# Moving one stream's first cross-attention keys and values to the start of the other stream's scan, with new issue orders

## The chip, the cores and the metric

The program runs on the eight cores of one Trainium2 chip. Every core runs the same program on four of the 32 batches, with no exchange between cores. The metric is the device time of the slowest core in microseconds (us); lower is better. A core has TensorE (PE, with its weight loads shown as PEld), VectorE (DVE), ScalarE (ACT), GpSimd (POOL) and SyncE (SP), each with its own instruction queue executed in order; the queues meet only at semaphores.

## The reference

Two decoder layers of width 128 on x (32 batches of 64 rows). Each layer is x + mixer(LN(x)), x + cross-attention(LN(x)), x + experts(LN(x)).

```python
# layer 0
combined = x @ in_proj_w; u, x_gate = split(combined)
u = silu(conv3(u) + conv_b)
delta, b, c = split(u @ x_proj_w); delta = softplus(delta @ dt_proj_w + dt_proj_b)
h = exp(delta_t * a) * h + delta_t * b_t * u_t ; y_t = h @ c_t        # the scan, 16 states
y = (y + u * D_param) * silu(x_gate) @ out_proj_w
q = x @ Wq * 64**-0.5; k, v = split(ctx @ Wkv)                         # 16 heads of 64
x = x + softmax(mask(q @ k.T)) @ v @ Wo + bo
x = x + mixture of 8 experts (256 hidden, silu(gate) * up, best two)
# layer 1: causal self-attention with rotary, 16 heads of 8; cross-attention to ctx; 8 experts of 512, relu, best two
```

The change concerns `k, v = split(ctx @ Wkv)` of the first cross-attention. It depends on the context alone, not on x.

## The kernel before, in words

A core's 256 rows are two streams, t = 0 and t = 1, of 128 rows each. `program(t)` lists the steps of a stream in their own order; `run` (on each engine) takes from the two lists alternately as many steps as `TURNS[engine]` says, so the interleaving is written out by hand for every engine. A step name stands for one function per engine that has work in it. In each function the waits stand ahead of the work.

The steps that matter here:

- `steps` (L498 on PE, L787 on ACT, L981 on DVE): projections of delta, b and c, and the softplus of delta.
- `spread` (L545, PE): rows of b (PSUM bank 3 of the stream) and c (bank 1) broadcast to 128 partitions, for two scan steps at once. `decay` (L770, ACT): four exponentials for one of eight scan steps. `copy_c` (L804, ACT): c rows out of PSUM. `scan` (L963, DVE): the product into bank 2 (L970), then the scan (L978). `weigh` (L902, POOL): state times c (L911). `add` (L563, PE): the two products are summed into bank 0 with an identity matrix. The two streams share the ring of three states and decays, so stream 1's scan follows stream 0's.
- `keys0` (L513 on PE, L762 on ACT): two halves of four key products of 128x128 each (an f32 product shows as two MATMUL records), copied to `KT`. `values_c` (L524, L766): two halves, one 512-column product each, copied to `V0`. Both are written to the banks that `context_bank(j)` names (L399), 3 for half 0 and 1 for half 1 of the stream.
- `gate_y`, `mix`, `stats`, `norm`: end of the mixer, residual, LayerNorm (reciprocal root on POOL, L892; transpose on PE, L455; copy to `xT` on ACT, L760).
- `queries0`, `scores0`, `max0`, `shift0`, `sum0`, `probs`, `values0`, `out0`: the first cross-attention. `context` prepares the second. `up`, `act`, `down`, `route`, `gates`, `expert_bias`: experts. `act` and `down` have DVE work (L1131, L1134; L1160). `project1`, `rotate`, `scores1`, `max1`, `values1`, `scale_out`, `turn_out`, `out1`, `queries_x`: attentions of layer 1.

PSUM has eight banks, of which bank i of stream t is 4t + i. `steps` of stream 1 uses bank 7, its bank 3. The input projection leaves stream-independent results in 2, 3 and 6; 6 holds the gate, which ACT reads and then signals `gate_ready`.

`WARM` gives a number of products on a zero tile (`warm`, 512 columns, bf16) that PE computes into a free bank ahead of a step. They keep PE occupied and nothing reads them.

In the order before, stream 0's keys follow its last scan step, and its values follow `gate_y`. Stream 1's keys stand between `add` 6 and `add` 7 of its scan, and its values come after `gate_y` of stream 1, one behind `gate_y` and one behind the first `down` of stream 0's experts.

Of the kernel before, what the change touches and what calls it, by code (L numbers as in the profile page):

```python
# [23 lines left out]
P = 128  # L24
# [6 lines left out]
HP = HEADS // 2  # L31
# [16 lines left out]
STEPS = N // PAIR  # L48
# [97 lines left out]
def scan(t):  # L146
    steps = [("spread", t, 0)]
    for s in range(STEPS):
        steps += [("decay", t, s)]
        if s % 2 == 0:  # L150
            steps.append(("copy_c", t, s // 2))
            if s // 2 + 1 < STEPS // 2:
                steps.append(("spread", t, s // 2 + 1))
        steps += [("scan", t, s), ("weigh", t, s)]
        if s == STEPS - 1:
            steps += [("keys0", t, 0), ("keys0", t, 1)]
        steps.append(("add", t, s))
        if t == 0 and s == STEPS // 2:
            steps.append(("masks", t))
    return steps  # L160
# [7 lines left out]
def program(t):  # L168

    steps = []  # L170
    steps += [("steps", t)] + scan(t) + [("gate_y", t), ("values_c", t, 0), ("values_c", t, 1), ("mix", t), ("stats", t, 1), ("norm", t, 1)]
    steps += [("queries0", t, 0), ("queries0", t, 1), ("scores0", t, 0), ("scores0", t, 1)]
    steps += [("max0", t, 0), ("shift0", t, 0), ("max0", t, 1), ("shift0", t, 1), ("sum0", t, 0), ("sum0", t, 1)]
    steps += [("probs", t, 0, 0), ("probs", t, 0, 1), ("values0", t, 0), ("values0", t, 1), ("out0", t, 0), ("out0", t, 1), ("context", t, 0), ("context", t, 1)]
    steps += [("stats", t, 2), ("norm", t, 2)] + experts(t, 0) + [("stats", t, 3), ("norm", t, 3)]
    steps += [("project1", t), ("rotate", t, 1), ("rotate", t, 0)] + attention(t, 1) + [("queries_x", t)] + attention(t, 2) + experts(t, 1)
    return steps
# [2 lines left out]

TURNS = {
    "tensor": (
# [4 lines left out]
    "scalar": (  # L187
# [3 lines left out]
    "gpsimd": (  # L191
        10, 2, 2, 4, 2, 2, 2, 4, 2, 4, 2, 1, 2, 5),
    "vector": (
        10, 1, 4, 2, 7, 6, 5, 1, 1, 1, 1, 2, 6, 4, 1, 1, 2, 2, 9, 4, 2, 1, 2, 4, 1, 3, 2, 1,
        1, 4, 2, 5, 1, 2, 1, 1, 1, 2, 1, 2, 3, 1, 3, 2, 1, 1, 4, 2, 2, 1, 2, 3, 1, 4, 1, 13,
        1, 1, 1, 1),
}


# [1 line left out]


WARM = {
    ("gate_y", 0): 2,
    ("norm", 1, 2): 1,
    ("norm", 1, 3): 3,
    ("out1", 1, 2): 1,
    ("probs", 0, 0, 0): 4,
    ("queries0", 0, 0): 4,
    ("scores1", 0, 1, 0): 3,  # L210
    ("scores1", 1, 1, 0): 6,
    ("turn_out", 0, 2): 1,
    ("values0", 0, 0): 3,
}
WARM_START, WARM_CONV = 9, 0
WARM_COLUMNS = 512
# [17 lines left out]
def build(nc, a, out):  # L234

    with ExitStack() as ctx:
        def sb(name, shape, dt=F32):
            return ctx.enter_context(nc.sbuf_tensor(name, shape, dt))
# [4 lines left out]
        def signals(names):  # L243
            return [signal(n) for n in names.split()]
# [13 lines left out]
        for pack_name, parts in PACKS.items():  # L258
            if pack_name not in FRONT:
                packs[pack_name] = sb(f"pack_{pack_name}", [P, sum(n for _, n in parts)])  # L260
            at = 0
# [14 lines left out]
        w_q0, w_kv0 = w["w_q0"], w["w_kv0"]  # L276
# [11 lines left out]
        stats = sb("stats", [P, NP, 6])  # L288
# [3 lines left out]
        xT, ctxT = sb("xT", [P, T]), sb("ctxT", [P, T])  # L292
# [23 lines left out]
        QT, KT = (sb(n, [P, HP, T]) for n in ("QT", "KT"))  # L316

        OT0 = early.rearrange("p k c t -> p (k c t)").rearrange("p (h t) -> p h t", h=HP)
        V0 = sb("V0", [P, NP, HP * P])
# [34 lines left out]
        inproj_done, conv_mid, conv_done, u_ready, gate_ready = signals("inproj_done conv_mid conv_done u_ready gate_ready")  # L354
# [8 lines left out]
        kv0_done, kv0_ready = by_stream("kv0_done kv0_ready")  # L363
# [19 lines left out]
        def at(t, i, n=512):  # L383
            return ps[:, BANKS * t + i, 0:n]
# [7 lines left out]
        def cols(t):  # L392
            return slice(t * P, (t + 1) * P)
# [2 lines left out]
        def norm_bank(l):  # L396
            return {1: 0, 2: 3}.get(l, 1)

        def context_bank(j):  # L399
            return (3, 1)[j]  # L400

# [37 lines left out]
        def _(pe):  # L439
            def mm(out_ap, lhsT, rhs, start=True, stop=True):  # L440
                return pe.matmul(out_ap, lhsT, rhs, start=start, stop=stop)  # L441
# [71 lines left out]
            def keys0(t, j):  # L513
                if j == 0:
                    pe.wait_ge(loaded["keys0"], 32)
                    pe.wait_ge(ctxT_ready, 1)
                    pe.wait_ge(bu_done[t], STEPS)
                else:
                    pe.wait_ge(c_copied[t], STEPS // 2)
                for i, h in enumerate(pairs(j)):  # L520
                    ins = mm(at(t, context_bank(j))[:, i * P:(i + 1) * P], w_kv0[:, h * P:(h + 1) * P], ctxT[:, cols(t)])
                ins.then_inc(kv0_done[t], 1)

            def values_of_context(t, j):  # L524
                pe.wait_ge(kv0_ready[t], j + 1)
                mm(at(t, context_bank(j)), ctxT[:, cols(t)], w_kv0[:, HP * P + j * 512:HP * P + (j + 1) * 512]).then_inc(kv0_done[t], 1)

            def project_values(b, src, w_qkv, batches):
                w_v = w_qkv[:, 2 * D:].rearrange("p (h e d) -> p e h d", e=2, d=HD)
# [15 lines left out]
            def spread(t, g):  # L545
                if g == 0:
                    pe.wait_ge(split_ready[t], 1)
                if g == 0 and t == 1:
                    pe.wait_ge(delta_ready[t], 1)
                if g >= 1:  # L550
                    pe.wait_ge(bu_done[t], 2 * g)
                for i in range(2 * PAIR):
                    n = 2 * PAIR * g + i
                    ins = mm(at(t, 3)[:, i * P:(i + 1) * P], sel[:, n:n + 1].to_broadcast([96, P]), bc_split[:, cols(t)])
                ins.then_inc(b_spread[t], 1)
                if g >= 1:
                    pe.wait_ge(c_copied[t], g)
                for i in range(2 * PAIR):
                    n = N + 2 * PAIR * g + i
                    ins = mm(at(t, 1)[:, i * P:(i + 1) * P], sel[:, n:n + 1].to_broadcast([96, P]), bc_split[:, cols(t)])  # L560
                ins.then_inc(c_spread[t], 1)
# [195 lines left out]
        def _(act):  # L757
# [3 lines left out]

            def copy_keys0(t, j):  # L762
                act.wait_ge(kv0_done[t], j + 1)
                act.copy(KT[:, j * HP // 2:(j + 1) * HP // 2, cols(t)], at(t, context_bank(j)).rearrange("p (h i) -> p h i", i=P)).then_inc(kv0_ready[t], 1)

            def copy_values0(t, j):  # L766
                act.wait_ge(kv0_done[t], 3 + j)
                act.copy(V0[:, t, j * 512:(j + 1) * 512], at(t, context_bank(j))).then_inc(kv0_ready[t], 1)

            def decays(t, s):  # L770

# [491 lines left out]
```

## Time and profile before

| what | us |
|---|---|
| three runs before: median (lowest, highest) | 175.43 (175.31, 175.84) |
| the profiled execution | 175.26 |
| span of its slowest core (6), first to last instruction | 173.5 |
| spans of the eight cores | 167.8 to 173.5 |
| PE busy on core 6 | 153.3 (88%) |
| DVE busy | 122.5 (71%) |
| ACT busy | 75.5 (44%) |
| POOL busy | 38.1 (22%) |

Busy time counts overlapping pipelined instructions once. A busy PE is an engine that had something in it, not one at its peak. The granted clock column of a view is a share of 2.4 GHz; 0.5 is 1.2 GHz. In a timeline row the first number is the start in us from the start of the core's span, the second the length in us, then engine, line, operation, output<-inputs, sizes and count; brackets hold the idle time just before it and what ended it. Rows with one count can merge several instructions.

### The profile page before, as it was taken

How to read it: one execution, taken by the hardware profiler on the slowest of the kernel's cores; microseconds unless marked ns; L12 is line 12 of the kernel's file. 1: busy time of each engine (PE TensorE's matmuls, PEld its weight loads, DVE VectorE, ACT ScalarE, POOL GpSimd, SP SyncE). 2: the span in 40 equal slices, each digit the busy share in tenths (PEclk: the TensorE clock that was granted, in tenths of full speed). 3: DMA queues.
4: the chain of work that ended last, by engine and by line, in shares of the span. 5: the costliest groups of instructions: out<-in, count | busy, mean ns of one | idle time of the engine just before them, and what ended most of it. 6: DMA issues, size and time to landing. Idle time of an engine off the chain costs nothing.

```text
span 173.5 us, 3615 instructions; the slowest of 8 cores (167.8 to 173.5 us)
## 1 busy us (share of the span) xinstructions
PE 153.3 (88%) x1385; PEld 123.3 (71%) x1385; DVE 122.5 (71%) x335; ACT 75.5 (44%) x202; POOL 38.1 (22%) x54
## 2 busy tenths in 40 slices
PE   7798189878998989999998799999799999989994
PEld 2376066666584878888997399777449769878994
DVE  0445799987789995777967967787696767447552
ACT  2145896526839883343451044324018235333320
POOL 5200066450437684010405000200300100000000
PEclk9999858999999999999999969999999999999999
DMA  6899999990000000000000000000000000000001
GB/s 157 222 284 400 329 317 390 342 325 18 0 4 0 4 2 0 4 0 0 4 2 0 4 0 0 4 0 2 4 2 0 4 0 0 4 0 0 0 4 30
DMA packets 2195, 12.40 MB, mean 72 GB/s; under 512 B 377, under 2 KB 1026, under 8 KB 1666
## 3 DMA queue, kind: packets, MB, share of 16 engines
q1 hardware_dynamic: 1744, 11.71, 20.4%
q10 hardware_dynamic: 434, 0.47, 0.9%
q8 instruction: 11, 0.18, 0.5%
q14 instruction: 6, 0.05, 0.1%
HBM read 12.04 MB, written 0.13 MB: 70 GB/s over the span
## 4 chain that ended last, share of the span: by engine, by line
PE 46%; issue 20%; DVE 10%; POOL 4%; ACT 0%; POOLq 0%; DVEq 0%
PE ps L441 43%; DVE swept L978 2%; PE ps L609 2%; POOL rstd L892 2%; POOL scores L915 1%; PE ps L455 1%; DVE xn L961 1%; DVE ps L970 1%; DVE row_max L1043 1%; DVE scores L1046 1%; POOL swept L911 1%; DVE V L1024 1%; DVE late L1067 1%; DVE stats L954 1%; POOL x_res L900 0%
## 5 line engine op out<-in xcount | busy, mean ns | idle before, releaser
L441 PE MATMUL ps<-xT,pack_moe 128*128 128x128 f32 x256 | 35.9, 286 | 0.4 <-ACT xT L760 0.4
L441 PEld LDWEIGHTS ps<-xT,pack_moe 128*128 128x128 f32 x256 | 32.6, 199 | 3.1 <-issue 2.9
L911 POOL TENSOR_TENSOR swept<-swept,c_copy 128x512 f32<-128x512 f32 x16 | 20.3, 1269 | 28.5 <-DVE swept L978 28.5
L892 POOL TENSOR_TENSOR rstd<-var_eps,half 128x1 f32<-128x1 f32 x12 | 6.6, 549 | 69.0 <-DVE var_eps L956 69.0
L978 DVE TENSOR_TENSOR_SCAN swept<-decay,ps 128x512 f32<-128x512 f32 x16 | 19.5, 1220 | 2.5 <-ACT decay L782 0.8
L441 PE MATMUL ps<-swept,ident 128*128 128x256 f32 x64 | 18.5, 426 | 3.0 <-POOL swept L911 3.0
L782 ACT ACTIVATE decay<-late,pack_mamba 128x128 f32<-128x128 f32 x64 | 20.1, 393 | 2.3 <-DVE late L1001 2.3
L1160 DVE SCALAR_TENSOR_TENSOR x_res<-ps,gate,x_res 128x128 f32<-128x128 f32 x32 | 11.1, 348 | 11.4 <-PE ps L441 10.7
L441 PEld LDWEIGHTS ps<-swept,ident 128*128 128x128 f32 x64 | 12.1, 208 | 6.3 <-POOL swept L911 5.0
L441 PE MATMUL ps<-pack_moe,pack_front 128*128 128x128 f32 x96 | 14.0, 282 | 0.2
L441 PE MATMUL ps<-pack_moe,swept 128*128 128x128 f32 x96 | 13.9, 281 | 0.0
L760 ACT COPY xT<-ps 128x128 f32<-128x128 f32 x12 | 3.2, 267 | 23.2 <-PE ps L455 23.2
L820 ACT ACTIVATE scores<-scores 128x512 f32<-128x512 f32 x12 | 7.6, 630 | 12.8 <-DVE scores L1086 7.8
L441 PE MATMUL ps<-warm 128*128 128x512 bf16 x37 | 11.7, 441 | 1.2 <-DVE warm L1169 1.2
L441 PEld LDWEIGHTS ps<-pack_moe,pack_front 128*128 128x128 f32 x96 | 12.0, 191 | 0.8 <-issue 0.5
L441 PEld LDWEIGHTS ps<-pack_moe,swept 128*128 128x128 f32 x96 | 12.0, 191 | 0.8 <-issue 0.5
L970 DVE TENSOR_TENSOR ps<-late,ps 128x512 f32<-128x512 f32 x16 | 11.1, 693 | 0.8
L441 PE MATMUL ps<-bc_split,sel 96*128 96x128 bf16 x64 | 5.6, 239 | 5.4 <-DVE ps L970 4.7
L441 PEld LDWEIGHTS ps<-bc_split,sel 96*128 96x128 bf16 x64 | 4.5, 109 | 6.7 <-DVE ps L970 4.9
L824 ACT COPY probsT<-ps 128x512 f32<-128x512 f32 x12 | 7.0, 582 | 5.0 <-PE ps L609 4.9
L851 ACT ACTIVATE gated<-ps 128x256 f32<-128x256 f32 x16 | 6.1, 384 | 6.5 <-PE ps L441 6.5
L609 PE MATMUL ps<-ident,scores 128*128 128x128 f32 x48 | 7.3, 275 | 0.6 <-POOL scores L915 0.6
(160 smaller groups left out, 259.6 us busy)
## 6 DMA issues: line engine op xcount, KB each, us to landing
pack_moe<-in_moe SPq DMA_DIRECT2D x1, 4120.0 KB, 34.4
pack_moe<-in_moe SPq DMA_DIRECT2D x1, 3076.0 KB, 23.0
pack_attn<-in_attn SPq DMA_DIRECT2D x1, 1088.0 KB, 13.7
pack_keys<-in_keys SPq DMA_DIRECT2D x1, 1024.0 KB, 9.3
pack_attn<-in_attn SPq DMA_DIRECT2D x1, 514.0 KB, 24.5
pack_front<-in_steps SPq DMA_DIRECT2D x1, 512.0 KB, 5.7
pack_attnx<-in_attnx SPq DMA_DIRECT2D x1, 385.0 KB, 14.1
pack_shape<-in_shape SPq DMA_DIRECT2D x1, 326.0 KB, 11.5
```

Source lines behind the costliest of these rows:

```text
L441: return pe.matmul(out_ap, lhsT, rhs, start=start, stop=stop)
L609: ins = pe.transpose(at(t, probs_bank(k) + j)[:, i * P:(i + 1) * P], scores[:, t, h * P:(h + 1) * P], ident)
L760: act.copy(xT[:, cols(t)], at(t, norm_bank(l), P)).then_inc(xT_ready[t], 1)
L782: ins = act.activation(decay[:, s % RING, i, c, :], delta[:, c, cols(t)], ACT.Exp, scale=a_neg[:, c, n:n + 1])
L820: act.activation(rows_of(t, j), rows_of(t, j), ACT.Exp).then_inc(exp_done[t], 1)
L824: act.copy(probsT[:, t, j * HP // 2:(j + 1) * HP // 2].rearrange("p h q -> p (h q)"), at(t, probs_bank(k) + j)).then_inc(pT_ready[t], 1)
L851: act.activation(gated[:, t, e % RING, :], at(t, e % RING, C0 * P), ACT.Tanh, scale=0.5).then_inc(tanh_done[t], 1)
L892: pool.tensor_tensor(rstd[:, t:t + 1], var_eps[:, t:t + 1], half[:, t:t + 1], ALU.pow).then_inc(rstd_ready[t], 1)
L911: pool.tensor_tensor(weighed[:, s % RING], state[:, s % RING], c_rows, ALU.mult).then_inc(hc_done[t], 1)
L970: dve.tensor_tensor(at(t, 2).rearrange("p (i c t) -> p i c t", i=PAIR, c=NC), du[:, :, cols(t)].unsqueeze(1).to_broadcast([P, PAIR, NC, P] ...
L978: dve.tensor_tensor_scan(state[:, s % RING].rearrange("p i c t -> p (i c t)"), decay[:, s % RING].rearrange("p i c t -> p (i c t)"), at(t, 2),
L1160: dve.scalar_tensor_tensor(x_res[:, t, :], at(t, 3, D), gate[:, t, e:e + 1], x_res[:, t, :], ALU.mult, ALU.add).then_inc(acc_done[t], 1)
```

## The change

1. For stream 1, `keys0` and `values_c` are now the first four steps of its program, ahead of `steps`. For stream 0 they stay where they were.
2. Stream 1's context banks become 2 and 1 of its four (PSUM 6 and 5) in place of 3 and 1.
3. Waits: on PE, `keys0` of stream 1 waits for `gate_ready` (bank 6 read) in place of that stream's last scan products and last `copy_c`; `spread` 0 of stream 1 also waits for all four context copies (`kv0_ready` of 4). The wait for the key weights, the mask and `ctxT` stays.
4. `TURNS` is new on all four engines, and `WARM` goes from 28 products to 14.

```diff
-        if s == STEPS - 1:
+        if t == 0 and s == STEPS - 1:
             steps += [("keys0", t, 0), ("keys0", t, 1)]
 ...
-    steps += [("steps", t)] + scan(t) + [("gate_y", t), ("values_c", t, 0), ("values_c", t, 1), ("mix", t), ("stats", t, 1), ("norm", t, 1)]
+    if t == 1:
+        steps += [(name, t, j) for name in ("keys0", "values_c") for j in range(2)]
+    steps += [("steps", t)] + scan(t) + [("gate_y", t)]
+    if t == 0:
+        steps += [("values_c", t, 0), ("values_c", t, 1)]
+    steps += [("mix", t), ("stats", t, 1), ("norm", t, 1)]
 ...
 WARM = {
-    ("gate_y", 0): 2,
-    ("norm", 1, 2): 1,
-    ("norm", 1, 3): 3,
-    ("out1", 1, 2): 1,
-    ("probs", 0, 0, 0): 4,
-    ("queries0", 0, 0): 4,
+    ("norm", 1, 3): 1,
+    ("probs", 0, 0, 0): 2,
+    ("queries0", 0, 0): 3,
     ("scores1", 0, 1, 0): 3,
-    ("scores1", 1, 1, 0): 6,
-    ("turn_out", 0, 2): 1,
-    ("values0", 0, 0): 3,
+    ("scores1", 1, 1, 0): 3,
+    ("turn_out", 0, 2): 2,
 }
 ...
-        def context_bank(j):
-            return (3, 1)[j]
+        def context_bank(t, j):
+            return ((3, 1), (2, 1))[t][j]
 ...
                 if j == 0:
                     pe.wait_ge(loaded["keys0"], 32)
                     pe.wait_ge(ctxT_ready, 1)
+                if t == 1:
+                    pe.wait_ge(gate_ready, 1)
+                elif j == 0:
                     pe.wait_ge(bu_done[t], STEPS)
                 else:
                     pe.wait_ge(c_copied[t], STEPS // 2)
 ...
                 if g == 0 and t == 1:
                     pe.wait_ge(delta_ready[t], 1)
+                    pe.wait_ge(kv0_ready[t], 4)
```

The rest of the diff passes `t` to `context_bank` and holds the new `TURNS`. Written out, these are the orders that they give (a step is name, stream, further indices), where they differ most:

```
PE before:  steps 0 | spread 0 0 | spread 0 1 | add 0 0 | add 0 1 | spread 0 2 | add 0 2 | add 0 3 | steps 1 | spread 0 3 | add 0 4
PE after:   steps 0 | spread 0 0 | keys0 1 0 | spread 0 1 | add 0 0 | keys0 1 1 | add 0 1 | spread 0 2 | add 0 2 | values_c 1 0
            | add 0 3 | values_c 1 1 | spread 0 3 | steps 1 | add 0 4
PE before:  add 1 6 | keys0 1 0 | keys0 1 1 | norm 0 2 | add 1 7 | up 0 0 0 | route 0 0 | gate_y 1 | values_c 1 0 | up 0 0 1 | up 0 0 2
            | down 0 0 0 | values_c 1 1 | norm 1 1 | up 0 0 3 | queries0 1 0 | down 0 0 1 | queries0 1 1 | scores0 1 0
PE after:   add 1 6 | add 1 7 | norm 0 2 | up 0 0 0 | route 0 0 | gate_y 1 | up 0 0 1 | up 0 0 2
            | down 0 0 0 | norm 1 1 | up 0 0 3 | queries0 1 0 | queries0 1 1 | down 0 0 1 | scores0 1 0
PE before:  down 1 0 6 | values1 0 2 1 | down 1 0 7 | turn_out 0 2 | out1 0 2 | norm 1 3 | project1 1
PE after:   down 1 0 6 | values1 0 2 0 | down 1 0 7 | values1 0 2 1 | turn_out 0 2 | norm 1 3 | out1 0 2 | project1 1
ACT before: decay 0 3 | decay 0 4 | copy_c 0 2 | decay 0 5 | decay 0 6 | steps 1 | copy_c 0 3 | decay 0 7 | keys0 0 0
ACT after:  decay 0 3 | keys0 1 0 | keys0 1 1 | decay 0 4 | values_c 1 0 | copy_c 0 2 | decay 0 5 | decay 0 6 | copy_c 0 3
            | values_c 1 1 | decay 0 7 | steps 1 | keys0 0 0
DVE before: route 0 0 | mix 1 | act 0 0 0 | stats 1 1 | norm 1 1      ...   scale_out 0 2 | down 1 0 7 | stats 1 3 | out1 0 2 | norm 1 3
DVE after:  route 0 0 | mix 1 | stats 1 1 | act 0 0 0 | norm 1 1      ...   down 1 0 7 | stats 1 3 | scale_out 0 2 | norm 1 3 | out1 0 2
```

Apart from these, a few neighbours change places: on ACT queries of stream 0 go ahead of `decay` 1 2, and on ACT and PE some expert steps pass attention steps; on DVE two expert steps of stream 0 move later within the last 15 us; on POOL `norm` steps that add a bias move by one place. No DMA is moved, on any queue.

## Rows read from the trace of the kernel before

**Rows 1.** The page, parts 1 and 2: busy shares, then tenths in 40 slices.
```profile
PE 153.3 (88%) x1385; PEld 123.3 (71%) x1385; DVE 122.5 (71%) x335; ACT 75.5 (44%) x202; POOL 38.1 (22%) x54
PE   7798189878998989999998799999799999989994
DVE  0445799987789995777967967787696767447552
```

**Rows 2.** Busy time by stretch on core 6; ends with clock, DMA share, GB/s.
```profile
17.80:22.40 4.60, 0.00 (x0) 0.00 (x0) 3.48 (x7) 3.78 (x13) 0.63 (x1) 0.82 0.99 332
22.40:27.00 4.60, 4.52 (x17) 3.33 (x18) 4.30 (x6) 3.71 (x12) 3.10 (x3) 0.50 0.98 334
45.00:66.00 21.00, 19.63 (x243) 15.54 (x242) 19.35 (x26) 15.21 (x39) 12.35 (x12) 1.00 0.01 2
69.00:93.00 24.00, 23.82 (x290) 21.16 (x289) 17.85 (x57) 9.43 (x21) 3.84 (x6) 1.00 0.01 2
```

**Rows 3.** Span and mean granted clock of three of the eight cores.
```profile
core 0: 170.2 us, clock 0.970
core 5: 173.1 us, clock 0.970
core 6: 173.5 us, clock 0.970
```

**Rows 4.** Instructions on tile pack_keys: ns min/median/max, then first and last start.
```profile
L441 PE MATMUL ps<-ctxT,pack_keys x32: 272/275/275, 37.8 to 67.9; 128*128 128x128 f32 x32
L441 PE MATMUL ps<-pack_keys,ctxT x8: 592/593/595, 42.3 to 74.5; 128*128 128x512 f32 x8
```

**Rows 5.** DMA issues: size and time from issue to landing.
```profile
pack_keys<-in_keys SPq DMA_DIRECT2D x1, 1024.0 KB, 9.3
```

**Rows 6.** Timeline of core 6 in stream 0's scan, 17.9 to 36.6 us.
```profile
17.92 0.35 ACT L797 COPY ctxT<-ps 128x256 f32<-128x256 f32 x1
22.48 1.03 PE L441 MATMUL ps<-bc_split,sel 96*128 96x128 bf16 x8 [4.69 <-DVE ps L970]
23.31 3.85 PE L441 MATMUL ps<-swept,ident 128*128 128x256 f32 x8
...
27.69 1.08 PE L441 MATMUL ps<-swept,ident 128*128 128x256 f32 x4
...
27.88 0.70 DVE L970 TENSOR_TENSOR ps<-late,ps 128x512 f32<-128x512 f32 x1
27.89 0.59 ACT L811 COPY c_copy<-ps 128x512 f32<-128x512 f32 x1 [1.41 <-PE ps L441]
28.37 2.44 ACT L782 ACTIVATE decay<-late,pack_mamba 128x128 f32<-128x128 f32 x8
...
32.07 1.22 DVE L978 TENSOR_TENSOR_SCAN swept<-decay,ps 128x512 f32<-128x512 f32 x1
```

**Rows 7.** Timeline of core 6 where stream 0's experts begin, 65.7 to 75.1 us.
```profile
65.69 1.27 POOL L911 TENSOR_TENSOR swept<-swept,c_copy 128x512 f32<-128x512 f32 x1 [0.52 <-DVE swept L978]
...
66.20 1.95 PE L441 MATMUL ps<-ctxT,pack_keys 128*128 128x128 f32 x16
...
69.25 1.05 PE L441 MATMUL ps<-xT,pack_moe 128*128 128x128 f32 x8
...
70.99 1.02 PE L441 MATMUL ps<-pack_keys,ctxT 128*128 128x512 f32 x2
...
71.85 1.95 PE L441 MATMUL ps<-xT,pack_moe 128*128 128x128 f32 x16
...
74.08 1.02 PE L441 MATMUL ps<-pack_keys,ctxT 128*128 128x512 f32 x2
...
74.94 0.27 PE L455 MATMUL ps<-ident,xn 128*128 128x128 f32 x1
```

**Rows 8.** PE's timeline between layers: core 6, then the same work on core 0.
```profile
99.27 2.08 PE L441 MATMUL ps<-xT,pack_moe 128*128 128x128 f32 x8
103.41 1.06 PE L441 MATMUL ps<-xT,pack_moe 128*128 128x128 f32 x8
...
97.57 1.16 PE L441 MATMUL ps<-xT,pack_moe 128*128 128x128 f32 x8
100.12 1.06 PE L441 MATMUL ps<-xT,pack_moe 128*128 128x128 f32 x8
```

**Rows 9.** Timeline of core 6 ahead of stream 1's self-attention.
```profile
124.61 0.61 DVE L1067 SCALAR_TENSOR_TENSOR late<-ps,pack_attn,pack_shape 128x128 f32<-128x128 f32 x2 [0.94 <-PE ps L441]
125.33 1.47 PE L441 MATMUL ps<-warm 128*128 128x512 bf16 x6
127.17 0.39 PE L441 MATMUL ps<-turn 128*128 128x256 bf16 x2 [0.37 <-DVE q L1071]
```

More of the change, by code:

```diff
@@ L182 @@
     "tensor": (
[4 rows of a table removed]
[4 rows of a table added]
     "scalar": (
[3 rows of a table removed]
[3 rows of a table added]
     "gpsimd": (
-        10, 2, 2, 4, 2, 2, 2, 4, 2, 4, 2, 1, 2, 5),
+        9, 1, 1, 1, 2, 4, 2, 2, 2, 4, 2, 4, 2, 2, 1, 1, 1, 3),
     "vector": (
-        10, 1, 4, 2, 7, 6, 5, 1, 1, 1, 1, 2, 6, 4, 1, 1, 2, 2, 9, 4, 2, 1, 2, 4, 1, 3, 2, 1,
-        1, 4, 2, 5, 1, 2, 1, 1, 1, 2, 1, 2, 3, 1, 3, 2, 1, 1, 4, 2, 2, 1, 2, 3, 1, 4, 1, 13,
-        1, 1, 1, 1),
+        10, 1, 4, 2, 7, 6, 5, 1, 1, 2, 1, 1, 6, 4, 1, 1, 2, 2, 9, 4, 2, 1, 2, 4, 1, 3, 2, 1,
+        1, 4, 2, 7, 1, 1, 2, 2, 1, 2, 3, 1, 3, 2, 1, 1, 4, 2, 2, 1, 2, 12, 1, 2, 1, 6, 1, 1,
+        1, 1),
 }
 WARM = {
-    ("gate_y", 0): 2,
-    ("norm", 1, 2): 1,
-    ("norm", 1, 3): 3,
-    ("out1", 1, 2): 1,
-    ("probs", 0, 0, 0): 4,
-    ("queries0", 0, 0): 4,
+    ("norm", 1, 3): 1,
+    ("probs", 0, 0, 0): 2,
+    ("queries0", 0, 0): 3,
     ("scores1", 0, 1, 0): 3,
-    ("scores1", 1, 1, 0): 6,
-    ("turn_out", 0, 2): 1,
-    ("values0", 0, 0): 3,
+    ("scores1", 1, 1, 0): 3,
+    ("turn_out", 0, 2): 2,
 }
@@ L520, in keys0 @@
                 for i, h in enumerate(pairs(j)):
-                    ins = mm(at(t, context_bank(j))[:, i * P:(i + 1) * P], w_kv0[:, h * P:(h + 1) * P], ctxT[:, cols(t)])
+                    ins = mm(at(t, context_bank(t, j))[:, i * P:(i + 1) * P], w_kv0[:, h * P:(h + 1) * P], ctxT[:, cols(t)])
                 ins.then_inc(kv0_done[t], 1)
@@ L525, in values_of_context @@
                 pe.wait_ge(kv0_ready[t], j + 1)
-                mm(at(t, context_bank(j)), ctxT[:, cols(t)], w_kv0[:, HP * P + j * 512:HP * P + (j + 1) * 512]).then_inc(kv0_done[t], 1)
+                mm(at(t, context_bank(t, j)), ctxT[:, cols(t)], w_kv0[:, HP * P + j * 512:HP * P + (j + 1) * 512]).then_inc(kv0_done[t], 1)
             def project_values(b, src, w_qkv, batches):
@@ L763, in copy_keys0 @@
                 act.wait_ge(kv0_done[t], j + 1)
-                act.copy(KT[:, j * HP // 2:(j + 1) * HP // 2, cols(t)], at(t, context_bank(j)).rearrange("p (h i) -> p h i", i=P)).then_inc(kv0_ready[t], 1)
+                act.copy(KT[:, j * HP // 2:(j + 1) * HP // 2, cols(t)], at(t, context_bank(t, j)).rearrange("p (h i) -> p h i", i=P)).then_inc(kv0_ready[t], 1)
             def copy_values0(t, j):
                 act.wait_ge(kv0_done[t], 3 + j)
-                act.copy(V0[:, t, j * 512:(j + 1) * 512], at(t, context_bank(j))).then_inc(kv0_ready[t], 1)
+                act.copy(V0[:, t, j * 512:(j + 1) * 512], at(t, context_bank(t, j))).then_inc(kv0_ready[t], 1)
             def decays(t, s):
```

14 rows, old and new, of the table TURNS are left out of this document.

## The prediction, made before the changed kernel had run

> **What bounds the kernel now.** I read the page's busy shares first, then the slices, then a table of busy time by stretch, and only then timelines. PE is in use for 88% of the span, DVE for 71% [rows 1], but the averages mix stages. In the slices and the stretches the reader should see three regimes [rows 1, 2]. From about 18 to 66 us the two scans run and DVE is the pace: it is in use for 4.30 of 4.60 us at 22 to 27 and for 19.35 of 21.00 at 45 to 66. Each of the eight steps of a scan costs a product and a scan on it. PE has holes there, the largest being 4.69 us ahead of 22.48 [rows 6]. From 69 to 93 us PE is the pace, with 23.82 of 24.00 us in use, and every product taken out of there should shorten the kernel. At 97 and 124 to 127 us both streams are between attentions and short chains DVE-PE bound them.
>
> The slowest core sets the time, and cores 5 and 6 stand out from core 0 by about 3 us [rows 3]. So I read core 6.
>
> **What is moved.** Stream 1's keys are eight key products, 16 of the 32 records of 0.27 us, and two values products, 4 of the 8 records of 0.59 [rows 4]. Back to back on PE, 16 key records last 1.95 us and two value records take 0.86 from their start to the next product (70.99 to 71.85, and again 74.08 to 74.94) [rows 7]. That is 1.95 + 2 x 0.86 = 3.67 us of PE and four ACT copies of about 0.59 (the c_copy row of the same size) [rows 6]. Nothing is added to DVE, POOL or a DMA queue. The keys' weights are asked for at the start and land 9.3 us later [rows 5], while `ctxT` is ready at 17.92 + 0.35 = 18.27; the first half can start then, in the hole. The new wait on the gate is met long before, since all of the mixer's first activations precede the scan. The new wait for four copies ahead of stream 1's first `spread` costs nothing either: ACT has done the fourth before `decay` 7 of stream 0, and behind it on PE stand only `gate_y` and what follows.
>
> **What it costs early.** The first key half (0.98 us) is free in the hole of 4.69 us. The second half now stands between `add` 0 and `add` 1, ahead of `spread` 2, and it matters at which clock PE works. The granted clock was 0.50 from 22.4 to 27.0, and there eight `add` records took 3.85 us against 1.08 for four at the full clock [rows 2, 6]. At half clock the second key half costs about 1.95. Counting on from 22.48 with half clock to 27: `spread` 1 and `add` 0 to about 24.9, keys to 26.8, `add` 1 to 27.8, `spread` 2 to 28.3 for its b rows, where DVE's product wanted them at 27.88 [rows 6]: 0.4 late. ACT is the second path. It has the two key copies ahead of `decay` 4 and then waits for `values_c` 0 on PE, which stands behind `add` 2, and behind that wait are queued `copy_c` 2 and `decay` 5 and 6. `add` 2 begins at about 28.3, the values at 29.3, their copy at 30.35 (1.05 after their start, as the 70.99 row and the copy at 72.05 give), `copy_c` 2 at 30.8, `decay` 5 at 31.3 to 32.6. The scan that needs it began at 32.07 [rows 6]. So about **0.6 us is lost**. If the clock is at half from 20.2 already when the keys run, it is 0.9; with one more half-clock half-us on each of the two paths, 1.25. If the clock stays full, `spread` 1 ends at 23.1, `add` 0 at 24.2, keys at 25.2 and all is in time: the loss is 0. Less than nothing is excluded, since DVE is the pace and gets nothing sooner. I take 0.6, nearest to the clock that the row shows. What ACT does later, stream 1's softplus behind `decay` 7, has slack: it used to end at 33.8 and DVE asks for it only about 6 us later.
>
> From there to 66 us DVE passes the delay on. Against it, the warm products ahead of `queries0` go from 4 to 3. They cover the wait for `xT`; 0.24 us each (1.47 for six [rows 9]) and the ACT copies lead me to 0.2 us sooner for the scores, bounds 0 and 0.3. The three ahead of `values0` and two ahead of `probs` lie beside DVE work in that stretch: nothing.
>
> **What it brings in the middle.** At 66.20 the keys filled a wait for POOL's last `weigh`, which ended at 66.96 [rows 7]; behind them `add` 7 came only at 68.38. Now it runs at 67.0 and frees `gate_y` 1 on DVE, while `up` 0 waits for the stream's `norm`, at 69.0 against 69.25: 0.25 us. Then two values products go, 1.72 us. PE being the pace until 93, the whole 1.97 is the upper bound. The first `down` needs DVE's `act`, though, which is now behind `stats` 1: with route done at 71.1, mix to 71.4, stats to 72.1, act to 72.95, `down` begins at 73.0 where it began at 73.64. PE idles for about 0.5 to 0.7. The transpose of stream 1 comes at 73.6 for 74.94, so **1.25 us is gained** and is kept as long as PE is busy. The lower bound is 0.4, if stream 1's attention chain does not move up.
>
> **What the rest brings.** At 98 us the one warm product ahead of `norm` goes: 0.2 us, bounds 0 and 0.2. Near 120 us DVE takes `down` 7 and `stats` 3 of stream 1 ahead of stream 0's `scale_out`, and PE the transpose ahead of `out1`. That brings the transpose about 0.7 sooner, but stream 0's `stats` 5 now lands between it and `rotate`, which begins at 124.3 for 124.61 [rows 9]: 0.35 us, bounds 0 and 0.7. The swaps among the last expert steps change no sum on PE, which has the work to the end: 0, with 0.3 to either side. ACT's swaps at 99 us delay an exponential by about 1 us behind which PE still has an `up`: 0.
>
> The **sum** against the profiled execution of 175.26 us (span 173.5, and 1.8 around it): 175.26 + 0.6 - 0.2 - 1.25 - 0.2 - 0.35 = 173.86. The median of the runs is 0.17 above that execution, which gives 174.03. I forecast **174.0 us**. By the bounds the same mechanism gives from 172.3 (no loss, then 0.3, 1.97, 0.2 and 0.7 gained) to 176.3 (1.25 lost, 0.4 gained in the middle and nothing else).
>
> **Clock and the page on it.** The row ahead of the half clock is a PE hole of 4.69 us, and the change puts one us of products in it [rows 2, 6]. The Trainium skill, "TensorE: Matmul & The Clock Gate", section "Why this matters for your kernels", asks for no long idle gaps between bursts of matmuls, or the clock falls back. In favour of the change this would keep the clock where the keys fill the hole. Against it, half of the warm products go. The trace agrees with the rule at 17.8 to 22.4, and what the two readings would make of the time is worked out in the two rivals below.
>
> **Rivals.** (1) The clock holds through the early hole. Then nothing is lost early, and stream 1 gains all of 1.97 in the middle: 175.43 - 0.2 - 1.97 - 0.2 - 0.35 = 172.7. For it speaks that the hole shrinks from 4.7 to about 3.2 us after the keys; against it that 3.2 us without a product remain. Chance 0.17.
>
> (2) The middle gain is hidden: stream 1's attention, not PE, sets when both streams reach 93. Then 0.4 remains of it: 175.43 + 0.6 - 0.2 - 0.4 - 0.2 = 175.2. For it speaks the order of DVE there, with 17.85 of 24.00 us in use [rows 2], against it PE's 23.82. Chance 0.2.
>
> (3) Slower: a trimmed warm place drops the clock in front of a PE-bound stretch. Core 6 shows the price. From the first to the third expert product at 99.27 it needed 4.14 us (to 103.41), and core 0 needed 2.55 from 97.57 to 100.12 [rows 8]: 1.59 us. This followed three warm products and a wait of 1.16 at 97. The place is 125.33: with three warm products in place of six PE is idle about 1.1 us there ahead of 127.17, where it is now idle 0.37 [rows 9], which is the pattern of 97. With the early loss at 1.25 and the rest as forecast: 175.43 + 1.25 - 0.2 - 1.25 - 0.2 - 0.35 + 1.6 = 176.3. It decides from the point at which the drop hits the slowest core, 5 or 6; on the others about 2 us of slack hides it. Against it: core 0 had the same pattern at 97 and no drop. Chance 0.18.
>
> **Numbers.** The forecast itself has 0.45. A measurement of this kernel tells about 0.3% from no change, 0.5 us. Faster than 174.9: nearly all of the forecast and (1), 0.6. Within 0.5 us: most of (2) and the forecast's edge, 0.2. Slower than 175.95: (3) and a little of the rest, 0.2. The range for 8 in 10 goes from 172.6 to 176.1.
>
> **What would show it.** Right: keys of stream 1 on PE from about 18.3, scan 5 of stream 0 starting 0.3 to 0.9 later against the scan's start, values' copy on ACT ahead of `copy_c` 2; `up` 1 of stream 0 right behind `gate_y` 1; stream 1's transpose about 1.3 us sooner against the end of the scans, and the first `down` waiting for DVE. Wrong: full clock from 20 to 27 (rival 1), no nearer `rotate` at 93 (rival 2), half clock behind 125 (rival 3). The least sure terms are the 0.6 and the 1.25.

## The result and the profile after

The changed kernel took 174.60 us (median of 17 runs) beside 175.39 for the kernel before on the same chips: a ratio of 0.995 with a 95% interval of 0.9926 to 0.9973. That is faster by 0.5%, or 0.8 us. The forecast was 174.0. Medians take in every execution; ratios, intervals and profiles leave out those in which one die had a lowered clock throughout, but for the profile of a1_changed_again, of which only cores 0 to 3 are used. In a later comparison on another chip, the same kernel had a ratio of 0.999 (0.9955 to 1.0027), so the gain is at the limit of what can be told.

The profiled execution took 174.35 us. The first two parts of its page, which answer to [rows 1]:

```profile
span 172.5 us, 3585 instructions; the slowest of 8 cores (167.2 to 172.5 us)
...
PE 150.6 (87%) x1371; PEld 122.1 (71%) x1371; DVE 121.3 (70%) x335; ACT 75.3 (44%) x202; POOL 38.0 (22%) x54
...
PE   7499469978997996889998799898799999989994
...
DVE  0444797689689997688967988886883767445852
...
PEclk9858957999999999999999999999978999999999
```

The slowest core is now core 4. PEclk has a second dip, at the 29th and 30th slice, where the kernel before has none; on the page of the kernel before, the second dip is at the 24th slice (the fall of core 6 at 99 us).

**The early stretch.** Core 4's timeline, to be laid beside [rows 6]; its first scan starts at 20.86, core 6's before at 20.47:

```profile
18.76 1.13 PE L442 MATMUL ps<-ctxT,pack_keys 128*128 128x128 f32 x8 [0.59 <-issue]
...
22.87 1.03 PE L442 MATMUL ps<-bc_split,sel 96*128 96x128 bf16 x8 [2.98 <-DVE ps L975]
...
23.70 2.02 PE L442 MATMUL ps<-swept,ident 128*128 128x256 f32 x4
...
25.51 1.91 PE L442 MATMUL ps<-ctxT,pack_keys 128*128 128x128 f32 x8
...
27.46 0.59 ACT L769 COPY KT<-ps 128x512 f32<-128x512 f32 x1 [1.29 <-PE ps L442]
...
28.86 0.70 DVE L975 TENSOR_TENSOR ps<-late,ps 128x512 f32<-128x512 f32 x1 [0.70 <-PE ps L442]
...
30.86 0.59 ACT L773 COPY V<-ps 128x512 f32<-128x512 f32 x1 [1.64 <-PE ps L442]
...
31.29 0.69 DVE L975 TENSOR_TENSOR ps<-late,ps 128x512 f32<-128x512 f32 x1
...
33.23 1.22 DVE L983 TENSOR_TENSOR_SCAN swept<-decay,ps 128x512 f32<-128x512 f32 x1 [1.25 <-ACT decay L787]
```

The first key half runs in the hole, the second at half clock in 1.91 us for the 1.13 of the first. DVE then waits 0.70 for b rows, ACT waits 1.64 for the values, and the sixth scan waits 1.25 for its decay. It starts 33.23 - 20.86 = 12.37 us after the first, before 32.07 - 20.47 = 11.60.

Of the two paths only ACT's counts. DVE waited 0.70 for the b rows, and still its product for the sixth scan starts 31.29 - 20.86 = 10.43 us after the first scan, before 31.30 - 20.47 = 10.83, because a mask operation ahead of it is 0.98 shorter (last section). Before, on core 6:

```profile
31.30 0.68 DVE L970 TENSOR_TENSOR ps<-late,ps 128x512 f32<-128x512 f32 x1
```

**The middle.** The same core; to be laid beside [rows 7]:

```profile
68.18 1.13 PE L442 MATMUL ps<-swept,ident 128*128 128x256 f32 x4 [0.79 <-POOL swept L916]
...
70.11 1.13 PE L442 MATMUL ps<-xT,pack_moe 128*128 128x128 f32 x8 [0.40 <-issue]
...
71.74 1.95 PE L442 MATMUL ps<-xT,pack_moe 128*128 128x128 f32 x16
...
74.21 0.71 PE L442 MATMUL ps<-pack_moe,pack_front 128*128 128x128 f32 x4 [0.52 <-DVE pack_front L1139]
...
74.76 0.27 PE L456 MATMUL ps<-ident,xn 128*128 128x128 f32 x1
...
93.34 1.13 PE L442 MATMUL ps<-xT,pack_attn 128*128 128x128 f32 x8 [0.45 <-ACT xT L765]
```

Stream 1's transpose stands at 74.76 - 20.86 = 53.90 us after the first scan, before at 74.94 - 20.47 = 54.47. It had been 0.77 late and is 0.57 early: 1.34 gained. The first `down` waits 0.52 for DVE.

**The late fall of the clock.** PE on the same core, to be laid beside [rows 8, 9]:

```profile
122.65 0.82 PE L442 MATMUL ps<-warm 128*128 128x512 bf16 x3
124.62 0.39 PE L442 MATMUL ps<-turn 128*128 128x256 bf16 x2 [1.15 <-DVE q L1076]
...
126.60 1.82 PE L442 MATMUL ps<-xT,pack_moe 128*128 128x128 f32 x8
128.21 0.43 PE L442 MATMUL ps<-pack_moe,xT 128*128 128x8 f32 x2
128.50 2.00 PE L442 MATMUL ps<-xT,pack_moe 128*128 128x128 f32 x8
...
130.78 1.06 PE L442 MATMUL ps<-xT,pack_moe 128*128 128x128 f32 x8
```

From the first to the third group of expert products it is 4.18 us at half clock, as on core 6 before at 99.27. The granted clock of 126.6 to 130.2 us on two cores (columns: stretch; its length; busy us and count of PE, PEld, DVE, ACT, POOL; clock; DMA share; GB/s):

```profile
core 0: us, PE busy (x) PEld busy (x) DVE busy (x) ACT busy (x) POOL busy (x), PEclk, DMA share, GB/s
126.60:130.20 3.60, 3.60 (x21) 3.60 (x21) 2.66 (x14) 2.25 (x7) 0.00 (x0) 0.58 0.00 0
...
core 1: us, PE busy (x) PEld busy (x) DVE busy (x) ACT busy (x) POOL busy (x), PEclk, DMA share, GB/s
126.60:130.20 3.60, 3.50 (x54) 3.20 (x52) 2.03 (x9) 1.90 (x6) 0.00 (x0) 1.00 0.00 0
```

Cores 0, 2, 3 and 4, the four slowest, fell there, and core 5 at the corresponding place, 4 to 5 us earlier, as its first scan began at 16.41 against 20.01 to 20.86. Cores 1, 6 and 7 did not, but had a fall near 64 us.

**A breakdown of every core.** Each core's span splits at the first and the last of its 16 scans. The part ahead of the first scan depends on when inputs land and lasts from 16.2 to 20.9 us in all kernels, so the core that starts last tends to be the slowest. The other two parts tell what a kernel does. This table has them for the profile of every kernel that is named below (us; "fall" is where a stretch of half clock began, counted from the span's start):

| kernel | first to last scan | last scan to end |
|---|---|---|
| before | 43.93; 45.40 with a fall at 35 to 37 (4 cores) | 107.5; 109.1 with a fall at 99 (core 6) |
| changed | 44.48 to 44.86; 44.04 to 44.10 on cores 1, 6, 7 | 106.9 to 107.0 with a fall at 126; 108.7* with one at 122; 106.4 with one at 64 |
| a2_warm6 | 43.94 to 44.83 | 105.3 to 105.4; 106.8 with a fall at 94; 106.4 with one at 63 to 66; 106.6* and 107.0* |
| a3_hole | 43.40 (3 cores), 45.40 to 45.56 (5) | 106.8 with a fall at 97 to 99 (4 cores), 108.4* (1); 108.5* and 108.7* with one at 121 to 124; 106.7* |
| a4_hole_warm6 | 43.52 to 43.64 (3), 45.41 to 45.67 (5) | 105.3; 106.8 with a fall at 97 to 99 (4 cores); 109.9* with one from 97.6 to 104.4 (core 5) |
| b1_values_late | 44.67 to 45.40 | 106.4; 107.5 with a fall at 68 (core 6); 108.1* |
| b2_move_alone | 44.52 to 45.12 | 107.0; 109.1 with a fall at 66 to 68 |
| b3_old_warm | 43.92 to 44.77 | 105.6; 107.2 with a fall at 95 |
| b5_hole_fill | 43.39 to 43.42 | 105.3 to 105.7; 106.4 on one core with a fall at 63 |
| c1_before_fill | 43.94; 45.40 with a fall at 33 to 37 (2 cores) | 107.5; 109.1 with a fall at 99 (3 cores) |
| c3_after_fill | 43.38 to 43.42 | 105.3; 106.9 with a fall at 123 (2 cores) |
| c2_hole_fill_oldwarm | 43.39 to 43.40 | 105.6 |
| c4_fill_6_6 | 43.37 to 43.40 | 105.3 |

The times with a star are long for a reason that has nothing to do with TensorE. From the end of the last DVE operation to the end of the span it is 2.0 us on most cores (2.3 at most), but 3.3 to 3.8 on those with a star, where the output lands late. The wait of the DMA queue for it, on cores 4 and 7 of a2_warm6:

```profile
SPq L237 <- DMA out_x<-x_res: 1.3, 1, 1.3
...
SPq L237 <- DMA out_x<-x_res: 2.9, 1, 2.9
```

With the clock up from the first scan on, the kernel before takes 43.93 + 107.5 = 151.4 us from there (cores 0, 2 and 7 of c1_before_fill). The changed orders take 43.4 + 105.3 = 148.7, read from c3_after_fill, b5_hole_fill and c4_fill_6_6, as no core of the changed kernel itself kept the clock. The change is worth 2.7 us by this. On the slowest cores of the two profiles it was 43.92 + 109.1 = 153.0 before and 44.70 + 106.9 = 151.6 after, 1.4 us; the falls cost 1.6 us in the first and 2.9 in the second.

### The profile page after: what moved, and what is told of

It reads as the page before. It is cut to its first block, busy times and chain, and to the rows that moved or that the text cites. A ratio compares the mean times of both kernels' runs of the same rounds, so it can differ in the third digit from the quotient of the medians.

```text
span 172.5 us, 3585 instructions; the slowest of 8 cores (167.2 to 172.5 us)
## 1 busy us (share of the span) xinstructions
PE 150.6 (87%) x1371; PEld 122.1 (71%) x1371; DVE 121.3 (70%) x335; ACT 75.3 (44%) x202; POOL 38.0 (22%) x54
## 4 chain that ended last, share of the span: by engine, by line
PE 34%; issue 17%; DVE 12%; POOL 1%; ACT 1%; POOLq 0%; DVEq 0%
PE ps L442 32%; DVE swept L983 4%; DVE ps L975 2%; PE ps L614 1%; POOL rstd L897 1%; PE ps L456 1%; DVE stats L959 1%; DVE V L1029 1%; DVE late L1072 1%; DVE xn L966 1%; DVE mean_var L960 1%; DVE var_eps L961 0%; DVE x_res L1165 0%; DVE Kx L1020 0%; POOLq L237 0%
## 5 line engine op out<-in xcount | busy, mean ns | idle before, releaser
L442 PE MATMUL ps<-warm 128*128 128x512 bf16 x23 | 7.5, 451 | 1.2 <-DVE warm L1174 1.2
```

## The experiments

The first four ran on one chip.

**a1_changed_again** is the changed kernel itself.

> The changed kernel unchanged, as the level for the three others on the same chip. Every theory expects 0.992 to 0.998 of the kernel before (174.0 to 175.0 us), PE at half clock on most cores for some 3 us from about 126 us on, and the sixth scan of stream 0 starting 12.4 us after its first (before: 11.6).

Ratio to before 0.9991 (0.9955 to 1.0027). It is the level for the next three. Of its cores 0 to 3, cores 2 and 3 repeat the half clock at 126 and core 0 has it at 123; core 1 fell at 66 instead.

**a2_warm6**: six warm products ahead of stream 1's first scores again.

```diff
-    ("scores1", 1, 1, 0): 3,
+    ("scores1", 1, 1, 0): 6,
```

> The changed kernel with six warm products ahead of scores1 of stream 1 in place of three; the rest untouched. Theory A (the trimmed warm products let the clock fall before the expert products at 126 us, on all the slow cores): the half clock there goes, two up groups and route take about 2.6 us from first to third instead of 4.2, and the kernel is 1.0 to 1.6 us faster than the changed one, near 173.3 us. Rival B (the fall at 126 comes from where the stage falls in time, not from the number of warm products): half clock stays, time within 0.3 us of the changed one.

Ratio 0.9927 (0.9889 to 0.9965), 1.1 us faster than a1 by the two ratios, whose intervals overlap slightly. PE on core 4, the same place:

```profile
122.16 1.47 PE L442 MATMUL ps<-warm 128*128 128x512 bf16 x6
124.13 0.39 PE L442 MATMUL ps<-turn 128*128 128x256 bf16 x2 [0.50 <-DVE q L1076]
...
126.11 1.16 PE L442 MATMUL ps<-xT,pack_moe 128*128 128x128 f32 x8
...
128.66 1.06 PE L442 MATMUL ps<-xT,pack_moe 128*128 128x128 f32 x8
```

2.55 us from first to third group in place of 4.18, and no core fell there. Theory A holds, rival B falls. The later profiles agree: with six products none of 72 cores fell between 120 and 131 us (nine kernels, before and c1 among them); with three it is 12 of 36 (five of the changed kernel, three of the four cores of a1, two each of a3 and c3, none of b1). Three products make the fall possible there, not certain. The slowest core of this profile, core 7, has a last part of 107.0 in place of 105.4. Its last DVE operation starts at 167.91, which is 103.0 us after its last scan as on core 4; what is longer is the output behind it. The clock fell there only at 170.8, after PE's last product.

**a3_hole**: both key halves in PE's hole.

```diff
 PE: spread 0 0 | keys0 1 0
+    | keys0 1 1
     | spread 0 1 | add 0 0
-    | keys0 1 1
     | add 0 1
```

> The changed kernel with the second half of stream 1's keys moved on PE to stand right behind the first half, in PE's hole ahead of the second spread. Theory C (the early loss of 0.77 us comes from where PE does the second key half and the values wait behind it): the sixth scan of stream 0 starts 11.6 to 11.9 us after its first in place of 12.4, and 0.5 to 0.8 us come off the changed kernel. Rival D (the loss is ACT's four copies themselves, wherever PE does the products): still 12.3 to 12.4, no gain.

Ratio 0.996 (0.9907 to 1.0013), no gain that can be told. The profile shows why: the cores split in two. PE's clock in the same stretch of time on cores 3 and 4:

```profile
core 3: us, PE busy (x) PEld busy (x) DVE busy (x) ACT busy (x) POOL busy (x), PEclk, DMA share, GB/s
24.20:30.00 5.80, 5.38 (x17) 3.95 (x18) 5.45 (x8) 2.37 (x7) 2.91 (x3) 0.50 0.98 344
...
core 4: us, PE busy (x) PEld busy (x) DVE busy (x) ACT busy (x) POOL busy (x), PEclk, DMA share, GB/s
24.20:30.00 5.80, 5.75 (x34) 3.69 (x33) 4.94 (x8) 3.66 (x12) 3.39 (x3) 0.98 1.03 342
```

And the sixth scan on core 0 (first scan at 20.50) and on core 4 (at 18.43):

```profile
33.69 1.22 DVE L983 TENSOR_TENSOR_SCAN swept<-decay,ps 128x512 f32<-128x512 f32 x1 [2.66 <-ACT decay L787]
...
29.51 1.22 DVE L983 TENSOR_TENSOR_SCAN swept<-decay,ps 128x512 f32<-128x512 f32 x1 [0.54 <-ACT decay L787]
```

Three cores have the sixth scan 11.06 to 11.08 us after the first, better than either theory said. Five have it 13.07 to 13.22 after, worse than the changed kernel. All eight fell to half clock. On the three it was 2.4 to 2.7 us after the first scan (21.1 to 24.5 on core 4, just ahead of the stretch shown), and on the five 3.4 to 3.6 us after it and for twice as long (24.1 to 30.9 on core 0), over the products that DVE and ACT wait for. Neither C nor D stands as put. The cost goes with the clock, and it depends on when it falls.

**a4_hole_warm6**: both edits.

> Both edits of the two runs before. Theories A and C together: 1.5 to 2.3 us faster than the changed kernel, about 172.5 us. If only one of A and C holds, that one's gain alone; if B and D hold, the changed kernel's time.

Ratio 1.0031 (0.9979 to 1.0082): miss. Five cores have the slow early variant (45.4 to 45.7) and each of these falls again at 97 to 99 us (106.8 for 105.3). On the slowest, core 5, this second fall lasted twice as long and the output was late besides (109.9). The gains of a2 and the good variant of a3 are on the other three cores, and the slowest core decides.

The next four ran on a second chip.

**b5_hole_fill**: a4 with nine warm products between the two key halves.

```diff
+    ("keys0", 1, 1): 9,
-    ("scores1", 1, 1, 0): 3,
+    ("scores1", 1, 1, 0): 6,
```

> Both halves of stream 1's keys in the hole, nine warm products between them so that PE is never without a product from 18 to 22.5 us after the start, and six warm products ahead of scores1 of stream 1. Theory E (the early stretch is set by the clock alone: with no fall, neither PE nor ACT is late): no half clock before 100 us, sixth scan 11.0 to 11.3 us after the first on every core, span 166 to 168.5 us, kernel near 171.5 us, 2 us better than the runs of the hole without the filling had. Rival F (the clock falls there whatever PE does, or the added products delay the second spread): 11.6 or more, 174 to 176 us.

171.07 us against 175.19, ratio 0.975 (0.9729 to 0.9772). Spans 165.1 to 169.3, no fall on PE after 12 us on seven cores, and the sixth scan 11.05 to 11.07 us after the first on every core. Theory E holds, but for one core that fell at 63 us, and F falls. PE on core 1:

```profile
18.43 1.13 PE L443 MATMUL ps<-ctxT,pack_keys 128*128 128x128 f32 x8 [0.59 <-issue]
19.39 2.11 PE L443 MATMUL ps<-warm 128*128 128x512 bf16 x9
21.33 1.05 PE L443 MATMUL ps<-ctxT,pack_keys 128*128 128x128 f32 x8
22.54 0.62 PE L443 MATMUL ps<-bc_split,sel 96*128 96x128 bf16 x8 [0.15 <-DVE ps L976]
```

**b1_values_late**: values products and copies of stream 1 at their old places and in the old banks.

```diff
 PE: gate_y 1
+    | values_c 1 0
     | up 0 0 1 | up 0 0 2 | down 0 0 0
+    | values_c 1 1
     | norm 1 1
```

> The changed kernel with stream 1's two values products and their ACT copies put back behind gate_y and behind the first down; keys stay early. Theory G (PE is the pace from 69 to 93 us, and what is taken out of there comes off): against the changed kernel, the early scan loses nothing (sixth scan 11.6 in place of 12.4), and the stretch from the last scan of stream 1 to the end grows by 1.2 to 1.7 us. Net 0.4 to 1.0 us slower than the changed kernel. Rival (the values are hidden in the middle): the rest grows by under 0.4 us, and the kernel is faster by the early gain.

Ratio 1.0042 (1.0016 to 1.0067). On the six cores without a fall after 37 us and without a late output, the part from the last scan to the end is 106.4 for the 105.3 of the kernels with the values moved: 1.1 us, just under what theory G gave, and the rival (under 0.4) falls. The sixth scan came 11.59 to 12.27 us after the first, on four cores at 11.6 as expected. The two scans together gained nothing even so (44.7 to 45.4), because the clock fell a second time at 30 to 34 us on every core and stream 1's scan ended 0.8 late. That there was less work on PE may be the reason; no run tests it.

**b2_move_alone**: the move, its banks and waits, in the old orders with the old warm products.

> Only the move of stream 1's keys and values (with its banks and waits) in the old orders and with the old 28 warm products. Theory: early loss 0.8 as in the changed kernel less what the later softplus order saved, middle gain about 1.2, so 0 to 0.7 us faster than before, 174.8 to 175.4 us, with no half clock at 126. Rival (the gain of the changed kernel is from its other orders and its warm products, the move itself costs): slower than before by 0.3 us or more.

Two executions, 175.87 and 176.78 us, stand against ten of before from 174.90 to 175.88 (median 175.15). They are 0.7 and 1.6 us slower; two are too few for an interval. The expected gain did not come, and the rival (0.3 us slower or more) is favoured. In the profile the cores without a fall after 30 us need 151.5 to 151.9 us from the first scan, hardly more than the 151.4 of the kernel before; the slowest, core 2, lost another 2.1 us to a fall at 68. ACT and DVE on core 1 (first scan at 20.34) show one place where time goes, the softplus of stream 1 (L799 to L803) behind the second values' copy and ahead of `copy_c`:

```profile
33.39 0.57 ACT L777 COPY V<-ps 128x512 f32<-128x512 f32 x1
33.97 0.38 ACT L799 ACTIVATE early<-ps 128x256 f32<-128x256 f32 x1
34.38 0.42 ACT L801 ACTIVATE early<-early 128x256 f32<-128x256 f32 x1
34.83 0.42 ACT L803 ACTIVATE early<-early 128x256 f32<-128x256 f32 x1
...
34.19 0.69 DVE L979 TENSOR_TENSOR ps<-late,ps 128x512 f32<-128x512 f32 x1 [0.52 <-PE ps L446]
```

With the old place of PE's `steps` ahead of the last `spread`, DVE waits 0.52 more for b rows. From sixth to last scan of stream 0 it is 4.99 us in place of 4.57. From the last scan to the end, the move alone brings 0.5 us (107.5 to 107.0). The new orders bring another 1.4 (to 105.6, with the old warm products, in b3 and c2), and the warm products that were taken away 0.3 (to 105.3).

**b3_old_warm**: the changed kernel with all 28 old warm products.

> The changed kernel with all of the old warm products (28 in place of 14). If trimming the places other than scores1 of stream 1 brings nothing, this equals the run with six there alone, 173.3 to 174 us; if the trimmed products stood on the path (0.2 us ahead of norm at 98, 0.2 ahead of the first queries), it is 0.3 to 0.5 us slower than that. No half clock at 126 in either case.

Ratio 0.9828 (0.9801 to 0.9856), 172.1 to 172.6 us. That is better than expected, and 1.2% better than the changed kernel's 0.995. Without a fall the last part is 105.6, so the restored products cost 0.3 us on the path, as said. They more than repay it: the four slowest cores did not fall again after 28 us until their last product was done.

The last four, on a third chip, separate clock and order. With 3 or 4 executions for each of three of them, their intervals are wider.

**c3_after_fill**: the changed kernel, with 13 warm products in what is left of the hole.

```diff
+    ("spread", 0, 1): 13,
```

> The changed kernel with 13 warm products on PE between the first key half of stream 1 and the second spread of stream 0; nothing else. Theory H (the 0.77 us lost early in the changed kernel are the half clock under PE's second key half, and not its place in the order): no half clock from 20 to 28 us, sixth scan 11.0 to 11.6 us after the first in place of 12.4 with the key half where the change put it, 0.8 to 1.3 us off the changed kernel (173.3 to 173.8 us); the half clock at 126 us stays. Rival I (the place costs even at full clock, since the values stand behind add 2): 12.0 to 12.4.

171.17 us, ratio 0.9782 (0.9704 to 0.986): 3 us better than the changed kernel by the ratios, more than twice what was expected. The clock of 20 to 30 us on core 1 is full:

```profile
20.00:30.00 10.00, 9.48 (x52) 6.00 (x50) 9.44 (x12) 7.86 (x24) 5.35 (x5) 1.00 0.98 339
```

The sixth scan is 11.06 us after the first on all eight cores, with the second key half still where the change put it. Theory H holds, I falls. On cores 0 and 2 the half clock at 123.5 to 126.9 is still there (106.9), but both start their first scan early (18.6), so it costs the kernel nothing; the late-starting ones did not fall. This is where the excess over the expectation comes from: 1.3 us are the early scan (44.70 to 43.39 on the slowest cores) and 1.6 the missing fall at 126. Whether the 13 products also keep the clock there on cores that start late is not shown.

**c1_before_fill**: the kernel before with 19 warm products in its hole.

```diff
+    ("spread", 0, 1): 19,
```

> The kernel before with 19 warm products ahead of the second spread of stream 0, in PE's hole. Theory H: the clock does not fall there, but PE's work was in time before, so the sixth scan stays 11.6 us after the first (0 to 0.5 sooner), and the kernel gains at most the falls that came later in some cores at 35 us: 0 to 1.5 us, 174 to 175.2 us. Rival J (nearly all of the gain of the filled version is the clock and not the move): 172 to 173 us.

175.14 us, ratio 0.9995 (0.9965 to 1.0026). Rival J falls. The early clock alone brings the old order nothing: the sixth scan stays at 11.60, and 109.1 with a fall at 99 stays on three cores. This also shows that the move and the orders are needed for the gain: with the hole filled in both kernels it is 151.4 - 148.7 = 2.7 us.

**c2_hole_fill_oldwarm**: b5 with all old warm products. **c4_fill_6_6**: b5 with six ahead of stream 0's first scores as well.

> The filled hole with both key halves, and all of the old 28 warm products. If warm products matter only where they keep the clock, this equals the filled version with six ahead of scores1 (171.1 us) within 0.3 us; if those of the other places stand on the path, it is 0.2 to 0.5 us slower (the product ahead of norm at 98 us, 0.2, is certain to).

> The filled version with six in place of three warm products ahead of scores1 of stream 0 too (at 97 us), where some cores of other runs fell to half clock. The products lie in a wait of 1.16 us, so they cost 0 if they fit; the filled version had no fall there on any core, so 171.1 us within 0.3. A theory that the wait there is shortened by them is excluded: it is DVE's rotation.

171.27 (0.9791, 0.9732 to 0.9851) and 170.81 us (0.977, 0.9708 to 0.9832). c2 has 105.6 on all cores: 0.3 us for the warm products on the path, as in b3. c4 has 105.3 on all eight and no fall after 12 us. It is the fastest median of all, though not to be told from b5 and c3.

## Why the prediction was right, and where it was not

The forecast was 174.0 and the time 174.6, on the forecast side and inside the range. The terms, with what they measured:

- **Early loss 0.6**: measured 0.77 on the profiled core, the sixth scan 12.37 after the first. ACT held behind the values is there as put, and c3_after_fill shows that without the half clock the whole loss goes. The b rows are late too, DVE waiting 0.70, but this path cost nothing in the end, since the product behind the mask starts 0.40 sooner than before. The 0.2 us that the count was short were there almost from its start: after the first scan the second key half begins at 4.65 us for the 4.43 counted, the values' copy at 10.00 for 9.88, the scan at 12.37 for about 12.2. The bound at full clock ("the loss is 0, less than nothing is excluded") was wrong: at full clock the sixth scan is 0.54 us sooner than before, 11.06 for 11.60. The forecast had DVE getting nothing sooner; the mask step on DVE ends 0.98 sooner (last section).
- **0.2 from one warm product fewer ahead of the first queries**: measured 0. From the last scan of stream 0 to the last of stream 1 it is 27.76 us before (43.92 - 16.16) and 27.77 on core 4 after (44.70 - 16.93). In b3_old_warm, with four products again, it is 27.76, so they are not on the path there.
- **Middle 1.25**: the transpose of stream 1 is 1.34 sooner, `project1` of stream 0 goes from 73.22 to 72.48 us after the first scan, that is 0.74 early having been 0.77 late: 1.51. Rival 2, that the gain stays hidden and 0.4 of it remains, falls with it. b1_values_late gives 1.1 of it to the values products, about what the forecast left them after the wait for `act`. DVE's `act` behind `stats` made `down` wait 0.52, as read.
- **0.2 at the norm**: measured 0.17 (the expert products behind it at 98.74 are 0.92 early for 0.75 just ahead).
- **0.35 near 120**: on two cores without a late fall up to there, core 1 before and core 1 of c3, `project1` of stream 1 moved from 101.83 to 99.03 us after the first scan and stream 0's scores at 93 from 76.65 to 74.59. 2.80 less 2.06 is 0.74 for this term and the last together, where 0.55 was said.
- **What rival 3 describes came true on the slowest cores**, though the time did not get longer by it, and this is the step that failed: three warm products and a wait of 1.15 us ahead of stream 1's scores let the clock fall on five of eight cores, at a price of 106.9 - 105.3 = 1.6 us, just what [rows 8] gave. The forecast gave it a chance of 0.18 and put the cost at 0. It had taken core 6's profile as the base with its own fall at 99 inside and let that stand. The changed core 4 has no fall at 99 and one at 126: two errors of 1.5 to 1.6 us with opposite signs. The other terms came out within 0.3 us of their sizes; that these two errors cancelled, and the time came out near 174.0, is luck.
- **Rival 1** (the clock holds through the hole, 172.7) did not happen by itself: all eight cores of the changed kernel fell at 16 to 21 us. With two key halves in the hole (a3_hole), five of eight cores fell later and at a worse moment. The Trainium skill, "TensorE: Matmul & The Clock Gate", section "Why this matters for your kernels", advises against long idle gaps between bursts; the runs agree where the whole gap is filled (b5, c3 and c1, with no fall from 15 to 30 us on any core). Filling more of it without filling it all did not help: on five cores of a3 the sixth scan came 13.1 to 13.2 us after the first, with one key half in the hole 12.2 to 12.5 on the same number of cores.

What stays open: whether a given core falls at 99, 126, 64 or 35 us changes from core to core for one program with the same instructions and the same waits after its first scan. No run here says what makes the choice.

## What to carry to other kernels

Judge a moved block of TensorE work at both clock levels, and per core: here the same order cost 0.77 us at half clock and gained 0.54 at full clock. When work is taken out of a hole or warm products are trimmed, read the granted clock behind the hole on every core, since the slowest core decides. Split each core's span at landmarks that all kernels share before comparing totals, the last computation among them, or two falls of the clock at different places will look like one small gain and a late output like a fall.

## What the runs showed of the hardware that was not expected

**Two DVE operations seem to wait for GpSimd.** The mask step (L1166 before, L1171 after; bf16, both inputs in SBUF) took 1.27 us in every core of before and 0.29 in every core of the changed kernel, for the same shape. Before, on core 6, with POOL's product beside it:

```profile
29.96 1.26 POOL L911 TENSOR_TENSOR swept<-swept,c_copy 128x512 f32<-128x512 f32 x1 [0.84 <-DVE swept L978]
30.10 1.27 DVE L1166 TENSOR_TENSOR bias<-bias,causal 128x256 bf16<-128x256 bf16 x1
```

After, on core 4, where POOL starts its product only at 32.06:

```profile
31.08 0.29 DVE L1171 TENSOR_TENSOR bias<-bias,causal 128x256 bf16<-128x256 bf16 x1
...
32.06 1.27 POOL L916 TENSOR_TENSOR swept<-swept,c_copy 128x512 f32<-128x512 f32 x1 [2.56 <-ACT c_copy L816]
```

Before, POOL's product starts 0.14 us ahead of the mask step, which ends about when POOL's ends. The changed orders delay POOL, not DVE: `copy_c` 2 stands behind the values' copy on ACT, so the product that reads it comes after the mask step. b1_values_late takes the values' copies away from there, and all its cores have POOL's product beside the mask step and 1.27 again, as those of c1_before_fill have. The eleven profiles with the copies there have 0.29 on every core. No run moves POOL's product and nothing else. The Trainium skill, "GPSIMD Engine Reference", section "Specifications", names SBUF interfaces shared with VectorE, with contention when a DVE instruction has two SBUF inputs, among other forms; the mask step has two, and the trace agrees for it. It hid 0.98 us on DVE's path of the kernel before. The changed order freed it, and at full clock 0.54 of it arrive: the rest goes to the scan's wait for ACT's decay (0.54 in the row of core 4 of a3_hole, where before there are 0.09 between product and scan). The cast at L989 (32x128, f32 to bf16, one input) took 0.89 us at 38.38 with a POOL product beside it, and 0.22 at 16.34 with none.

**Thirteen products on a zero tile came with 3 us**, against 0.8 for the change itself, once the change had put work behind the hole; nineteen in the kernel before brought nothing (0.9995).
